# Conditioning turned by plain transposes, mask product on 128 rows, and two layer norms applied by GpSimd in a new order

## What was changed

The turned conditioning is made by four transposes of 128x128, and VectorE adds the four partial sums in a reduction of its own. The row of the first mask becomes a tile of 128 rows, of which all but the first are zero, and its product with ones runs over 128 rows. The b and c norms are applied by GpSimd. All steps, banks and dummy products are given anew; of those lists only a part is shown.

```diff
-WARM_UP = 68
+WARM_UP = 60
...
-        cond=(46,),
+        cond=(64,),
...
-        film0=(84,),
-        film_t0=(102,),
+        film0=(75,),
+        film_t0=(91,),
...
     "dve": dict(
-        b_norm=(106, 115, 136, 161),
-        c_norm=(152, 170, 187, 210),
-        z_stats=(3, 6, 12, 16),
-        mask0=(2,),
-        z_norm=(5, 14, 19, 25),
-        cond_silu=(10,),
-        k0_max=(21, 39, 60, 77),
+        z_stats=(2, 6, 10, 12),
+        mask0=(8,),
+        z_norm=(4, 14, 17, 30),
+        cond_silu=(51,),
+        k0_max=(25, 34, 55, 94),
...
-        mask1=(31,),
+        mask1=(19,),
...
     "act": dict(
...
-        x_t0=(9, 22, 32, 63),
-        cond=(7,),
+        x_t0=(7, 21, 26, 71),
+        cond=(29,),
...
     "pool": dict(
+        b_norm=(93, 112, 151, 171),
+        c_norm=(141, 162, 203, 219),
...
 FILL = {
-    "k0": (22, 0, 0, 0),
-    "out0": (0, 7, 0, 0),
-    "y_t1": (0, 8, 0, 0),
-    "out1": (0, 0, 0, 2),
+    "k0": (14, 0, 0, 0),
+    "y1": (0, 0, 0, 7),
+    "y_t1": (7, 0, 0, 0),
 }
...
@@ -263,12 +262,12 @@
         film_e = [sb(f"film_e{n}", [P, 2 * HALVES, SEQS]) for n in range(2)]
         film = [sb(f"film{n}", [P, 2, HALVES, SEQS]) for n in range(2)]
         cond_tanh, cond_silu = (sb(n, [SEQS, E]) for n in ("cond_tanh", "cond_silu"))
-        cond_t, chunk_sum = sb("cond_t", [P, CHUNKS, CHUNK_ROWS]), sb("chunk_sum", [P, SEQS])
+        cond_t = sb("cond_t", [P, CHUNKS, CHUNK_ROWS])
         ident, functions = sb("ident", [P, P]), sb("functions", [1, 1])
         head_of, quad_of, quad_mask = sb("head_of", [P, HH]), sb("quad_of", [P, QUAD]), sb("quad_mask", [P, HH, DH])
         parity = sb("parity", [P, 2])
         ones_bf = sb("ones_bf", [P, P], BF16)
-        mask0_i, mask0_row = sb("mask0_i", [1, SEQS * T], I32), sb("mask0_row", [1, SEQS * T], BF16)
+        mask0_i, mask0_row = sb("mask0_i", [1, SEQS * T], I32), sb("mask0_row", [P, SEQS * T], BF16)
         mask1_rest = sb("mask1_rest", [SEQS, T])
         mask1_parts, mask1_rows = sb("mask1_parts", [SEQS, PIECES, T], BF16), sb("mask1_rows", [P, SEQS * T], BF16)
         bias_v1 = sb("bias_v1", [P, SEQS, D])
@@ -302,8 +301,8 @@
 
         pool_step, ident_ready, heads_ready, sums_ready, v1_blocks_ready, bias_v1_ready = (
             sem(n) for n in ("pool_step", "ident_ready", "heads_ready", "sums_ready", "v1_blocks_ready", "bias_v1_ready"))
-        cond_tanh_ready, cond_silu_ready, cond_t_ps, cond_t_ready, chunk_sum_ready, mask0_ready, mask1_ready, ones_ready, dve_step = (
-            sem(n) for n in ("cond_tanh_ready", "cond_silu_ready", "cond_t_ps", "cond_t_ready", "chunk_sum_ready", "mask0_ready", 
+        cond_tanh_ready, cond_silu_ready, cond_t_ps, cond_t_ready, mask0_ready, mask1_ready, ones_ready, dve_step = (
+            sem(n) for n in ("cond_tanh_ready", "cond_silu_ready", "cond_t_ps", "cond_t_ready", "mask0_ready", 
                              "mask1_ready", "ones_ready", "dve_step"))
         film_ps, film_row_ready, film_t_ps, film_ready = (
             [sem(f"{n}{k}") for k in range(2)] for n in ("film_ps", "film_row_ready", "film_t_ps", "film_ready"))
@@ -409,11 +408,9 @@
             def turned_film(layer):
 
                 pe.wait_ge(film_row_ready[layer], 1)
-                pe.wait_ge(chunk_sum_ready, 1)
                 take(f"film_t{layer}", 0, film_ready[layer])
                 for j in range(2 * HALVES):
-                    mm = pe.matmul(bank(f"film_t{layer}", 0)[:, j * SEQS:(j + 1) * SEQS], film_row[layer][:, j * P:(j + 1) * P], chunk_sum[:, :],
-                                   start=True, stop=True)
+                    mm = pe.transpose(bank(f"film_t{layer}", 0)[:, j * P:(j + 1) * P], film_row[layer][:, j * P:(j + 1) * P], ident[:, :])
                 mm.then_inc(film_t_ps[layer], 1)
 
 
@@ -442,8 +439,8 @@
                     if t == 0:
                         pe.wait_ge(mask0_ready, 1)
                         pe.wait_ge(wk0_in, 16)
-                    pe.matmul(bank("k0", t)[:, 0:D].rearrange("p (h n) -> p h n", h=HALVES), ones_bf[0:1, :],
-                              mask0_row[0:1, t * P:(t + 1) * P].unsqueeze(1).to_broadcast([1, HALVES, P]),
+                    pe.matmul(bank("k0", t)[:, 0:D].rearrange("p (h n) -> p h n", h=HALVES), ones_bf[:, :],
+                              mask0_row[:, t * P:(t + 1) * P].unsqueeze(1).to_broadcast([P, HALVES, P]),
                               start=True, stop=False, skip_group_check=True)
                     by_channel(bank("k0", t), x_t[:, t, :, :], wk[0], fresh=False).then_inc(k0_ps, 1)
                 for t in turn(step, start["q0"]):
@@ -638,11 +635,13 @@
 
             def prepare_film(layer):
 
-                ps = bank(f"film_t{layer}", 0)[:, 0:2 * HALVES * SEQS].rearrange("p (j s) -> p j s", s=SEQS)
+                strips = bank(f"film_t{layer}", 0).rearrange("p (j k r) -> p j r k", k=CHUNKS, r=CHUNK_ROWS)[:, :, 0:SEQS, :]
                 dve.wait_ge(film_t_ps[layer], 1)
                 dve.wait_ge(first_in, 16)
-                done(dve.tensor_tensor(film_e[layer][:, :, :], ps, column(f"emb_b{layer}", 0, 2 * HALVES).unsqueeze(2).to_broadcast([P, 2 * HALVES, SEQS]),
-                                       ALU.add))
+                done(dve.tensor_reduce(film_e[layer][:, :, :], strips, AX.X, ALU.add))
+                settle()
+                done(dve.tensor_tensor(film_e[layer][:, :, :], film_e[layer][:, :, :],
+                                       column(f"emb_b{layer}", 0, 2 * HALVES).unsqueeze(2).to_broadcast([P, 2 * HALVES, SEQS]), ALU.add))
                 done(dve.tensor_scalar(film_half[layer][:, :, :].rearrange("p g h -> p (g h)"),
                                        column(f"film_scale{layer}", 0, 2 * HALVES), FILM_PART[layer], None, ALU.mult))
                 settle()
@@ -668,6 +667,7 @@
                 dve.tensor_tensor(mask1_parts[:, 2, :], mask1_rest[:, :], mask1_parts[:, 1, :], ALU.subtract).then_inc(mask1_ready, 1)
 
             dve.memset(ones_bf[:, :], 1.0).then_inc(ones_ready, 1)
+            done(dve.memset(mask0_row[:, :], 0.0))
             done(dve.memset(v1[:, :, :, :, :, :].rearrange("p t s q o c -> p (t s q o c)"), 0.0))
             settle()
             for o in range(2):
@@ -684,14 +684,14 @@
                     dve.bn_stats(stats["z"][:, t, :], x_tile(t)).then_inc(stats_done["z"], 1)
                     dve.wait_ge(stats_done["z"], t + 1)
                     dve.bn_aggr(mv["z"][:, t, :], stats["z"][:, t, :]).then_inc(mv_done["z"], 1)
-                for s, dst, src in (("z", xn, x_tile), ("b", yn, y0_tile), ("c", xn, x_tile), ("e", yn, y1_tile)):
+                for s, dst, src in (("z", xn, x_tile), ("e", yn, y1_tile)):
                     for t in turn(step, start[f"{s}_norm"]):
                         dve.wait_ge(rstd_done[s], t + 1)
                         dve.tensor_scalar(dst[:, t, :], src(t), mv[s][:, t, 0:1], rstd[s][:, t, :], ALU.subtract, ALU.mult
                                           ).then_inc(norm_done[s], 1)
                 for _ in turn(step, start["mask0"]):
                     dve.wait_ge(mask0_in, 16)
-                    dve.tensor_scalar(mask0_row[:, :], mask0_i[:, :], 1.0, -HIDDEN, ALU.is_equal, ALU.mult).then_inc(mask0_ready, 1)
+                    dve.tensor_scalar(mask0_row[0:1, :], mask0_i[:, :], 1.0, -HIDDEN, ALU.is_equal, ALU.mult).then_inc(mask0_ready, 1)
                 for _ in turn(step, start["cond_silu"]):
                     dve.wait_ge(cond_tanh_ready, 1)
                     dve.scalar_tensor_tensor(cond_silu[:, :], cond_tanh[:, :], 1.0, cond_sb[:, :], ALU.add, ALU.mult).then_inc(cond_silu_ready, 1)
@@ -699,9 +699,6 @@
                     dve.wait_ge(cond_t_ps, 1)
                     dve.tensor_scalar(cond_t[:, :, 0:SEQS], bank("cond_t", 0)[:, 0:CHUNKS * SEQS].rearrange("p (k s) -> p k s", s=SEQS), 0.5, None,
                                       ALU.mult).then_inc(cond_t_ready, 1)
-                    dve.wait_ge(ident_ready, 1)
-                    dve.tensor_reduce(chunk_sum[:, :], ident[:, :].rearrange("p (k r) -> p r k", r=CHUNK_ROWS)[:, 0:SEQS, :], AX.X, ALU.add
-                                      ).then_inc(chunk_sum_ready, 1)
                 for t in turn(step, start["k0_max"]):
                     dve.wait_ge(k0_ps, t + 1)
                     dve.tensor_reduce(k0_max[:, t, :, :].rearrange("p h s -> p (h s)"), bank("k0", t)[:, 0:D].rearrange("p (g n) -> p g n", n=T),
@@ -881,6 +878,12 @@
                     k = k0_e[:, t, :, :].rearrange("p h (s n) -> p (h s) n", n=T)
                     pool.tensor_tensor(k, k, k0_rec[:, t, :, :].rearrange("p h s -> p (h s)").unsqueeze(2).to_broadcast([P, HALVES * SEQ, T]),
                                        ALU.mult).then_inc(k0_norm_done, 1)
+                for t in turn(step, start["c_norm"]):
+                    pool.wait_ge(rstd_done["c"], t + 1)
```

(144 more changed lines are left out.)

## What the kernel has to compute

```python
# layer 0: linear attention
xn = layernorm(x, norm_scale, norm_bias)
q, k, v = xn @ Wq + bq, xn @ Wk + bk, xn @ Wv + bv
k = where(mask == 1, -inf, k); v = where(mask == 1, 0, v)
q, k = softmax(q, channels of a head), softmax(k, tokens)
y = q @ (k^T v)                                    # by head
scale, shift = split(silu(cond) @ film_W + film_b) # one row for each sequence
x = x + silu(layernorm(y) * (1 + scale) + shift) @ out_W + out_b
# layer 1: the same frame around softmax attention
att = softmax(q k^T + (1 - mask1) * -1e6)          # by head
y = att @ v
x = x + silu(layernorm(y) * (1 + scale) + shift) @ out_W + out_b
```

## Where the time went without the edit

| | before |
|---|---|
| measured time, median of 3 runs | 74.05 us (74.04 to 74.16) |
| the profiled execution: time, span | 73.99 us, 72.1 us |
| spans of the 8 cores | 71.6 to 72.1 us |
| TensorE products, busy | 65.7 us (91%) |
| VectorE busy | 55.3 us (77%) |
| ScalarE busy | 46.7 us (65%) |
| GpSimd busy | 34.4 us (48%) |
| share of the chain that ended last: TensorE, VectorE, GpSimd, DMA, issue | 44%, 23%, 8%, 8%, 7% |

### One profiled run, no edit

One profiled execution on the slowest core, in us unless ns is written; L12 is line 12 of the kernel. 1 busy time (PEld: TensorE's weight loads), 2 busy tenths in 40 slices (PEclk: granted clock), 3 DMA queues, 4 the chain that ended last, 5 costly groups with the idle time before them and its releaser, 6 DMA issues.

```text
span 72.1 us, 2298 instructions; the slowest of 8 cores (71.6 to 72.1 us)
## 1 busy us (share of the span) xinstructions
PE 65.7 (91%) x867; PEld 53.5 (74%) x867; DVE 55.3 (77%) x159; ACT 46.7 (65%) x143; POOL 34.4 (48%) x75
## 2 busy tenths in 40 slices
PE   3999699968999999999999969999999999998950
PEld 3999597837976496659677749997988889865820
DVE  2955489999568989969978879949899985796240
ACT  0260708709782862979569834796699899999900
POOL 5733453853324464066639499994033037464000
PEclk9999999999999999999999999999999999999999
DMA  0999999997970000000000000000000000000224
GB/s 1 275 159 242 321 275 288 286 295 236 341 298 8 10 0 0 0 0 9 0 0 5 0 0 9 0 0 0 0 9 0 0 9 0 9 0 0 73 73 145
DMA packets 2092, 6.09 MB, mean 84 GB/s; under 512 B 409, under 2 KB 1049, under 8 KB 1698
## 3 DMA queue, kind: packets, MB, share of 16 engines
q1 hardware_dynamic: 1504, 4.25, 20.5%
q10 hardware_dynamic: 578, 1.71, 7.7%
HBM read 5.41 MB, written 0.52 MB: 82 GB/s over the span
## 4 chain that ended last, share of the span: by engine, by line
PE 44%; DVE 23%; POOL 8%; DMA 8%; issue 7%; ACT 3%; SPq 1%; POOLq 1%; DVEq 0%; ACTq 0%
PE psum L395 11%; DMA by_seq_sb<-in_by_seq 8%; PE psum L574 6%; PE psum L590 4%; PE psum L541 4%; PE psum L381 4%; PE psum L387 4%; PE psum L605 3%; POOL c_rstd L853 3%; DVE xn L690 3%; DVE yn L690 2%; PE psum L562 2%; ACT h L930 2%; DVE c_stats L777 2%; POOL b_rstd L853 2%
## 5 line engine op out<-in xcount | busy, mean ns | idle before, releaser
L921 ACT ACTIVATE x_t<-psum,first_sb 128x128 f32<-128x128 f32 x16 | 6.4, 454 | 4.9 <-PE psum L381 4.9
L395 PE MATMUL psum<-x_t,w_sb 128*128 128x128 f32 x64 | 8.1, 277 | 0.0
L395 PEld LDWEIGHTS psum<-x_t,w_sb 128*128 128x128 f32 x64 | 7.5, 192 | 0.2 <-issue 0.2
L951 ACT ACTIVATE k_e<-psum,k_shift 128x64 f32<-128x64 f32 x16 | 4.8, 314 | 3.3 <-DVE k_shift L717 3.3
L422 PE MATMUL psum<-ones_bf 128*128 128x128 bf16 x68 | 5.9, 271 | 1.1 <-DVE ones_bf L670 1.1
L930 ACT ACTIVATE h<-psum,film 128x64 f32<-128x64 f32 x16 | 5.2, 405 | 2.7 <-DVE film L654 1.9
L896 POOL TENSOR_TENSOR v<-v,bias_v 128x512 f32<-128x512 f32 x4 | 4.8, 1197 | 4.4 <-ACT v L980 4.4
L422 PEld LDWEIGHTS psum<-ones_bf 128*128 128x128 bf16 x68 | 5.7, 128 | 1.1 <-DVE ones_bf L670 1.1
L980 ACT ACTIVATE v<-psum,first_sb 64x128 f32<-64x128 f32 x16 | 4.9, 360 | 1.4 <-PE psum L541 1.3
L796 DVE TENSOR_REDUCE scores_max<-psum 128x8 f32<-128x512 f32 x8 | 5.3, 680 | 0.0
L801 DVE TENSOR_TENSOR scores<-psum,scores_max 128x512 f32<-128x512 f32 x8 | 5.2, 682 | 0.1
(11 more groups left out here) (128 smaller groups left out, 168.6 us busy)
## 6 DMA issues: line engine op xcount, KB each, us to landing
film_w_sb<-in_film_w SPq DMA_DIRECT2D x2, 1024.0 KB, 9.5
w_sb<-in_w SPq DMA_DIRECT2D x1, 1024.0 KB, 10.1
wo_sb<-in_wo ACTq DMA_DIRECT2D x1, 640.0 KB, 9.1
x_rest_sb<-in_x_rest SPq DMA_DIRECT2D x1, 384.0 KB, 5.4
wq_sb<-in_wq ACTq DMA_DIRECT2D x1, 384.0 KB, 7.1
wv_sb<-in_wv ACTq DMA_DIRECT2D x1, 384.0 KB, 7.7
out<-x_rest_sb SPq DMA_DIRECT2D x3, 128.0 KB, 1.8
wk_sb<-in_wk ACTq DMA_DIRECT2D x1, 256.0 KB, 3.3
```

The costliest lines, as they stand in the source:

```text
L395: mm = pe.matmul(dst[:, c], weights[:, k, c], x_t[:, k, :], start=(fresh and k == 0), stop=(k == HALVES - 1), skip_group_check=not fresh)
L921: ins = act.activation(x_t[:, t, half, :], ps[:, half * P:(half + 1) * P], ACT.Identity, bias=column(f"norm_bias{layer}", half), scale=col ...
```

## On the chip

Run time went up by 0.69%.

The changed kernel took 74.69 us as the median of 20 runs (74.02 to 75.39), against 74.05 us (73.83 to 74.32, 20 runs) before: a ratio of 1.0069, with a 95% interval of 1.0048 to 1.009. It is slower by 0.7%. The ratio leaves two of the twenty runs out as slow, and is not the quotient of the two medians.

What follows compares the result with a forecast made beforehand. It took TensorE, busy in 91% of the span, as the bound. Gains of 0.9 + 0.4 + 0.3 + 0.3 less 0.7 us made 1.2 us, giving a forecast of 72.9 us, range 71.9 to 74.0 us.

Steps and rivals of the forecast that it cites:

- the price of the eight GpSimd norms: Middle b and c norms: eight GpSimd operations slower than unhindered VectorE ones, plus new waits of the order, cost 0.7 us.
- strongest way to the other side: GpSimd norms take well over 1 us each and queue, TensorE waits for each middle tile: 74.9 us; chance of slower 0.13.
- The relief of VectorE: Second layer's normalised x: moving VectorE's 1.12 us norm to GpSimd saves 0.3 us of TensorE's 0.6 us wait.
- The earlier start: First tile: ScalarE's conditioning tanh goes behind three gains, so it and part of its load wait leave the path: 0.9 us.
- The plain transposes: Turned conditioning rows: four transposes replace eight passes, saving 0.7 us of TensorE work, of which 0.4 us was counted.
- The order: Reshuffled steps: gains of 0.9 us at the start and 0.3 us at the scaled k; its new waits within the 0.7 us charge.
- the wait for the scaled k: TensorE's 0.8 us wait for GpSimd's k shrinks by 0.3 us, as the second mask's split precedes the first k maximum.

## Afterwards

### Why the prediction was wrong

The measured outcome, 0.7% slower, is the sum of two large parts of opposite sign. The main cause is the move of the b and c norms from VectorE to GpSimd, where each takes 1.22 us. On VectorE they took 0.40 to 0.59 us in the same order, and 0.41 to 0.78 us in the kernel before (means of the groups). With both norms back on VectorE, and all else of the change kept, the kernel took 71.81 us, a ratio of 0.965 to the kernel before against 1.0069 with them on GpSimd: the move costs 4.2%, or 3.1 us (the intervals of the ratios leave some 0.5 us either way; by the mean of the eight cores, 72.03 against 69.58 us, it is 2.5 us, and the rest of the change gains 2.3 us). The old kernel with that move alone took 77.51 us against 74.29 us, 3.2 us more. The rest of the change gains 3.5%, or 2.5 us on the 74.29 us that the old kernel took there. 3.1 - 2.5 = 0.6 us, and the measured ratio gives 0.5 us.

- **The step that failed is the price of the eight GpSimd norms.** The prediction took a GpSimd sum of two tensors (0.72 us for 128x256) as the nearest row and charged 0.7 us for the eight norms and all new waits together. The norm is another form: one tensor and two per-row scalars, subtract and multiply. It took 1.22 to 1.25 us in each of eight instances, and what was charged at 0.7 us in all came to 3.1 us. The prediction named just this as its strongest way to the other side, "well over 1 us for each normalisation" with 74.9 us, said that no row priced it, and gave all of slower 0.13. An unpriced form that is used eight times in the middle of the kernel deserved far more. That its 74.9 us lies so near to 74.69 us is in part luck, as no sum led to it, and both the loss and the gains were larger than those counted.
- **Most of them lie on the path.** The prediction did not say how many it counted there. The chain of the changed kernel holds six:

```profile
26.66 1.23 POOL yn L886
...
31.64 1.22 POOL xn L883
...
33.78 1.22 POOL yn L886
...
35.90 1.25 POOL xn L883
...
38.05 1.22 POOL yn L886
...
44.86 1.23 POOL xn L883
```

  Six times some 1.23 us are 7.4 us. At 0.5 to 0.6 us on VectorE they would be 3.0 to 3.6 us, so 3.8 to 4.4 us are added there as an estimate from these rows, some of which is hidden again. Cutting the c norm alone to 64 of 256 channels, 0.59 us each, in the same queue, brought the time to 72.76 us, 1.9 us less by the ratios, so the length of the operation is nearly all that is paid.

- **The relief of VectorE had the wrong sign.** The prediction counted 0.3 us of gain because VectorE's norm of the third tile of x was stretched to 1.12 us beside GpSimd work. The stretch is real, but the GpSimd norm is longer than even the stretched one, and it ended a queue that GpSimd worked off without a pause of more than 0.1 us: on core 3 the third turned tile came 3.6 us later than before. With both norms on VectorE in the new order it came 0.2 us later than before, and that norm took 0.40 us, so the stretch goes without the move.

- **A second-hand cost.** The first b norm on GpSimd pushed two GpSimd sums into the time in which VectorE makes the first conditioning factors. The timeline of the changed kernel, GpSimd first and then VectorE:

```profile
22.39 1.23 POOL L886 TENSOR_SCALAR yn<-y,b_mv,b_rstd 128x256 f32<-128x256 f32 x1
23.59 0.73 POOL L904 TENSOR_TENSOR x_rest_sb<-x_rest_sb,wo_sb 128x256 f32<-128x256 f32 x1
24.27 1.04 POOL L892 TENSOR_TENSOR bias_v<-wo_sb,first_sb 128x512 f32<-128x512 f32 x1
...
23.67 1.67 DVE L649 SCALAR_TENSOR_TENSOR film<-film_e,film_half 128x16 f32<-128x16 f32 x2
```

  Two operations on 16 columns took 1.67 us and ended when the two sums did; with both norms on VectorE the same pair took 0.26 us. The Trainium skill, in "SBUF — State Buffer", section "Who interferes with whom", has a VectorE instruction with two SBUF inputs contend with a GpSimd instruction that reads SBUF; this row agrees. With only the c norm back on VectorE the operation had a mean of 522 ns over the kernel, against 172 ns with both back, and the time was 72.52 against 71.81 us. How much of those 0.7 us is this stretch was not tried.

- **The earlier start came at half its size.** The prediction counted 0.9 us for putting the tanh of the conditioning behind ScalarE's first gains. In the two profiled executions the first product of the k stage started at 8.26 us instead of 8.71 us as the mean of the eight cores. On core 7, whose rows the prediction used, it started at 8.11 us instead of 9.02 us; on core 3, the slowest of the changed kernel, at 8.55 us, where it had been 8.44 us. VectorE now makes the mask row behind the statistics of the second tile, and on core 3 those waited for their load until 7.48 us (its chain: start us, us, what):

```profile
7.50 0.44 DVE z_stats L684
...
7.96 0.18 DVE z_mv L686
8.15 0.30 DVE mask_row L694
```

  The profile puts TensorE's 0.7 us wait down to ScalarE's gain, but that gain had been done at 7.95 us; the mask row, done at 8.45 us, is the operand that came last. That it is the cause is read from these times and was not tried by a run.

- **The plain transposes gained nothing by themselves.** They are as cheap as counted: one conditioning row takes 0.63 us against 0.95 us. But the kernel before with only these transposes and the mask product on 128 rows had a ratio of 1.0025 (0.9994 to 1.0057), though TensorE's busy time fell by 1.7 us, some 0.4 us of it in dummy products. The wait for the k that GpSimd scales grew from 0.8 to 1.3 us instead, and others beside it. Of the 1.9 us of gains that were counted, these 0.4 us were wrong as a separate term.

- **The order was underrated.** The prediction allowed 0.9 us for the start and 0.3 us for the wait for the scaled k. Nothing of the 2.5 us was seen with the new products in the old order, so it comes from the new order or needs it; the order with the old products was not tried. The visible parts are the start and the wait of 0.8 us for the scaled k, which is gone. How the rest divides among the moved stages was not tried.

- **Two rivals fell.** That the new order is at fault would have left the kernel with both norms on VectorE at 74.2 us or more; it took 71.81 us. And with ScalarE's load of the silu table put back behind the last copies of the turned probabilities the kernel took 75.37 us, a ratio of 1.0141, no faster than with it ahead (1.0069).

### What to carry to other kernels

Before work is moved to another engine to relieve one, find a row with the same form of instruction on that engine, scalars included; a row of the same size with another form was wrong here by 1.7 times (0.72 against 1.22 us). Shares of busy time don't justify the move: VectorE was at 77% and GpSimd at 48%, but six of the eight norms stood on the chain, where only their length counts. And when a change bundles a new order with a new engine, try them apart: here the new order with its products was worth 2.5 us of gain and the engine 3.1 us of loss. A tile that comes late in the timeline does not yet say which of the two made it late; the same stamps in a kernel that has only one of them do.

### What the runs showed of the hardware

- GpSimd's one-tensor operation with two per-row scalars took 1.22 us on 128x256 and 0.59 us on 128x64, while its sum of two tensors took 0.62 to 0.73 us on 128x256. The Trainium skill, in "GPSIMD Engine Reference", section "Engine selection", puts GpSimd at about half of VectorE's speed for two inputs and near its speed for one input. The first agrees roughly (0.62 us against 0.42 us for VectorE's sums, 1.5 times); the second does not for this form, which took three times the 0.40 us of VectorE, and here the measurement decides.
- A product over one row of the mask made TensorE's products behind it longer. With the order kept, the 32 k products behind the mask products took a mean of 288 ns when those ran over 1 row, and 275 ns when they ran over 128 rows, though the mask product itself took 0.27 to 0.28 us either way.
- VectorE's pair of small operations with two SBUF inputs was stretched to 1.67 us beside GpSimd's sums. It took 0.34 us while GpSimd ran a norm from 35.90 to 37.15 us, and a VectorE product of two 128x256 tiles took 0.42 us inside the norm that ran from 26.66 to 27.89 us (core 3 of the changed kernel):

```profile
27.42 0.42 DVE L633 SCALAR_TENSOR_TENSOR h_silu<-h_tanh,h 128x256 f32<-128x256 f32 x1 [0.77 <-ACT h_tanh L971]
...
36.24 0.34 DVE L649 SCALAR_TENSOR_TENSOR film<-film_e,film_half 128x16 f32<-128x16 f32 x2
```

  So a running norm on GpSimd did not hold VectorE up in these two places, though it reads SBUF. The two are not free of each other, though: in the old kernel with both norms on GpSimd, the norm of the first tile of x began 0.09 us after such a VectorE product and took 1.44 us instead of 1.22 us, on each of the eight cores within 0.01 us. That the order of the two decides is not shown.
